# Scores in four banks, folded queries in two halves, and a last output product from f16 halves, in the second attention layer

### Which function is being tuned?

```python
q_hk = (hidden_q @ Wq.T).reshape(b, s, H, K)                  # s = 112, H = 16, K = 128
q_big = jnp.einsum('bshk,hkq->bshq', q_hk, w_kc_q)
...
q_r = jnp.einsum('bshq,hqr->bhsr', q_big, W_qr)
k_r = jnp.einsum('bld,hdr->bhlr', kv_rope, W_kr)              # l = 375, d = 128
scores = jnp.einsum('bhsr,bhlr->bhsl', q_r, k_r)
attn = jax.nn.softmax(scores, axis=-1)
ctx_c = jnp.einsum('bhsl,bld->bhsd', attn, kv_rope)
ctx_lat = jnp.einsum('bhsd,hkd->bshk', ctx_c, w_kc_kv)
out = ctx_lat.reshape(b, s, H * K) @ Wo.T                     # then x + tanh(g) * out, layer norm, feed-forward
```

### What was edited?

In steps 4 and 7 each of the four heads' scores has a PSUM bank of its own, and no wait for the exponential; the order of TensorE's and VectorE's work in these steps is changed accordingly. The folded queries of step 4 are computed in two halves of two heads, in two banks, with copies and low halves of their own. The last group's output product is made from f16 halves: ScalarE and VectorE split the weight (scaled by 4) into high and low halves in step 7, into the first buffer of `wq`, and the latent product is split likewise. The dummies of step 4 go, those of step 7 are 6 instead of 10, and two of VectorE's weight conversions for the feed-forward go behind the norm.

```diff
+WO_SCALE = 4.0
-WARM_SOFTMAX = (10, 6)
+WARM_SOFTMAX = 6
...
+        wo16 = wq[:, 0].rearrange("p h c k -> p (h c k)").bitcast(F16)\
+            .rearrange("p (h i n) -> p h i n", h=HG, i=2)
+        lat16 = lat[:, 1].rearrange("p h s -> p (h s)").bitcast(F16)\
+            .rearrange("p (i h s) -> p i h s", i=2, h=HG)
...
+        def sc_bank(G, h):
+
+            if G == GROUPS:
+                return (0, 1, 2, 6)[h]
+            return (0, 1, 2, 5)[h] if G == 2 * GROUPS - 1 else SC[h % 2]
...
-            def qd_folded():
-
-                for terms in (((0, 0), (1, 0)), ((0, 1),)):
-                    for h in range(HG):
...
+            def qd_folded(half, terms):
+
+                for h in (2 * half, 2 * half + 1):
...
             def scores(G, h):
+                first = G == FOLDED and h < 2
+                if h == 0 and not first:
+                    pe.wait_ge(qd_high, G + 1)
+                if h == 0 and first:
+                    pe.wait_ge(qd_high0, 1)
+                if h == 2 and G == FOLDED:
+                    pe.wait_ge(qd_high, G + 1)
...
-                if h >= 2:
+                if h >= 2 and G not in (GROUPS, 2 * GROUPS - 1):
                     pe.wait_ge(exp_done, HG * G + h - 1)
...
+            def last_out():
+
+                pe.wait_ge(lat_out, 2 * GROUPS)
+                for bank, cols in OUT1:
+                    for i, k in ((0, 0), (0, 1), (1, 0)):
+                        if i == 1:
+                            pe.wait_ge(lat_low, 1)
+                        for h in range(HG):
+                            if cols.start == 0 and i == 0:
+                                pe.wait_ge((wo_high, wo_low)[k], h + 1)
+                            last = nc.tensor.matmul(ps[0:S, bank, cols], lat16[:, i, h],
+                                                    wo16[:, h, k, cols], start=False,
+                                                    stop=(i == 1 and h == HG - 1))
+                    last.then_inc(out_done, 1)
...
+            def first_scores_of_1():
+
+                scores(GROUPS, 0)
+                qd_folded(1, LATE)
+                scores(GROUPS, 1)
+                qh(GROUPS + 1, (0,))
+                scores(GROUPS, 2)
+                scores(GROUPS, 3)
+                qh(GROUPS + 1, (1, 2, 3))
+
+            def last_scores():
+
+                for h in range(HG):
+                    scores(2 * GROUPS - 1, h)
+                out_(2 * GROUPS - 2, (0, 1))
+                keep_warm(WARM_SOFTMAX, lat_bank(2 * GROUPS - 1))
+
+            def finish(G):
+
+                turn(G)
+                pv(G)
+                if G == GROUPS:
+                    qd_(G + 1)
+                else:
+                    out_(G - 1, (2,))
+                lat_(G)
                 if G == 2 * GROUPS - 1:
                     out_(G - 1, (3,))
...
-            qd_folded()
-            qh(GROUPS + 1, (0,))
+            EARLY, LATE = ((0, 0), (1, 0)), ((0, 1),)
+            qd_folded(0, EARLY)
+            qd_folded(0, LATE)
+            qd_folded(1, EARLY)
             for G in range(GROUPS, 2 * GROUPS):
                 step(G)
-            out_(2 * GROUPS - 1, (0, 1, 2, 3))
+            last_out()
...
+            def wo_halved(h):
+                if h == 0:
+                    act.wait_ge(wo_in[1], 16 * GROUPS)
+                    act.wait_ge(qh_done, qh_count(2 * GROUPS - 2))
+                nc.scalar.activation(wo16[:, h, 0], wo[:, 1, h], ACT.Copy,
+                                     scale=WO_SCALE).then_inc(wo_high, 1)
...
-            step(2 * GROUPS - 1, spread(w_high, 2 * CHUNKS - 4, 1, 0, 0, 0, 0))
+            step(2 * GROUPS - 1, [[], [], [(w_high, 2 * CHUNKS - 4)], [(wo_halved, 0), (wo_halved, 1)],
+                                  [(wo_halved, 2), (wo_halved, 3)]])
...
-                normalise(G, 0)
-                more(0)
-                maximum(G, 2)
-                normalise(G, 1)
-                maximum(G, 3)
-                normalise(G, 2)
+                if G in (GROUPS, 2 * GROUPS - 1):
+                    more(0)
+                    maximum(G, 2)
+                    normalise(G, 0)
+                    maximum(G, 3)
+                    normalise(G, 1)
+                    normalise(G, 2)
...
+            def wo_rest(h):
+                dve.wait_ge(wo_high, h + 1)
+                low_half(wo16[:, h, 1], wo[:, 1, h], wo16[:, h, 0], WO_SCALE).then_inc(wo_low, 1)
...
-                step(G, [[], [], lows[0:2] if G > GROUPS else [], [], lows[2:5], lows[5:8]]
-                     if G < 2 * GROUPS - 1 else [[], [], lows[0:2], [], [], lows[2:4]])
+                step(G, [[(folded_low, 1)] if G == GROUPS else [], [],
+                         lows[0:2] if G > GROUPS else [], [], lows[2:5], lows[5:8]]
+                     if G < 2 * GROUPS - 1 else
+                     [[], [], lows[0:2], [(wo_rest, 0), (wo_rest, 1)],
+                      [(wo_rest, 2), (wo_rest, 3)], []])
+            dve.wait_ge(lat_out, 2 * GROUPS)
+            low_half(lat16[:, 1].rearrange("p h s -> p (h s)"), ps[:, lat_bank(2 * GROUPS - 1), 0:N],
+                     lat16[:, 0].rearrange("p h s -> p (h s)"), 1.0 / WO_SCALE).then_inc(lat_low, 1)
             add_attention(1)
             norm(2, 2)
             norm_out(2, xT16)
-            for i in range(4 * CHUNKS - 6, 4 * CHUNKS):
+            for i in range(4 * CHUNKS - 8, 4 * CHUNKS):
                 w_low(i)
```

More of the change, by code:

```diff
@@ L177, in flamingo @@
         TRB = (0, 1, 6)
+        QDB2 = 3
         QBB0 = ((3, 4, 5), (0, 1, 6))
@@ L222, in flamingo @@
                              "qd_high", "pv_out", "lat_out")]
+        qd_done0, qd_high0, qd_out0 = [
+            sem("folded_" + n) for n in ("qd_first_half", "qd_high_first", "qd_out_first")]
         rope_mul, rope_add = sem("rope_mul"), sem("rope_add")
@@ L243, in flamingo @@
             sem("wq_v_" + n) for n in ("high", "low", "kept", "high_on_pool")]
+        wo_high, wo_low, lat_low = [sem(n) for n in ("wo_high_half", "wo_low_half", "lat_low_half")]
         xn_high, xn_high2, xn_low, xn_copied = [
@@ L569, in fold @@
                 last.then_inc(fold_done, 1)
-            def qd_folded():
-                for terms in (((0, 0), (1, 0)), ((0, 1),)):
-                    for h in range(HG):
[L575 to L582, removed]
+            def qd_folded(half, terms):
+                for h in (2 * half, 2 * half + 1):
+                    if terms[0] == (0, 0):
+                        if h == 2:
+                            pe.wait_ge(fold_low, 1)
+                        else:
+                            pe.wait_ge(fold_parted, h + (h < 2))
+                    for i, k in terms:
+                        for c in range(DK):
+                            if h == 0:
+                                if i == 0 and k == 0 and c == 0:
@@ L583, in qd_folded @@
                                     pe.wait_ge(xn_high, 1)
-                                if h == 0 and i == 0 and k == 0 and c == DK // 2:
+                                if i == 0 and k == 0 and c == DK // 2:
                                     pe.wait_ge(xn_high2, 1)
-                                if h == 0 and k == 1 and c % 2 == 0:
+                                if k == 1 and c % 2 == 0:
                                     pe.wait_ge(xn_low, c // 2 + 1)
[L588 to L592, removed]
@@ L593, in qd_folded @@
-                last.then_inc(qd_done, 1)
-            def scores(G, h):
+                            at = (h % 2) * S
+                            last = nc.tensor.matmul(ps[:, (QDB, QDB2)[half], at:at + S],
+                                                    wq16[:, FOLDED % 2, h, i, c], xn16[:, k, c],
+                                                    start=(h % 2 == 0 and i == 0 and k == 0 and c == 0),
+                                                    stop=(h % 2 == 1 and k == 1 and c == DK - 1),
+                                                    skip_group_check=True)
@@ L596, in scores @@
+                if terms[0] == (0, 1):
+                    last.then_inc((qd_done0, qd_done)[half], 1)
+            def scores(G, h):
+                first = G == FOLDED and h < 2
[5 more added lines that the diff above has]
+                    pe.wait_ge(qd_high, G + 1)
                 if h == 0:
-                    pe.wait_ge(qd_high, G + 1)
@@ L606, in scores @@
                     if h == 0 and i == 1:
+                        pe.wait_ge(*((qd_out0, 1) if first else (qd_out, G + 1)))
+                    if h == 2 and i == 1 and G == FOLDED:
                         pe.wait_ge(qd_out, G + 1)
-                    last = nc.tensor.matmul(ps[0:S, SC[h % 2], 0:L],
+                    last = nc.tensor.matmul(ps[0:S, sc_bank(G, h), 0:L],
                                             qd16[:, i, at:at + S], kvT16[:, k],
@@ L685, in step @@
                                     ((0,), (1,), (2, 3)), ((), (), ()))[G]
+                if G == GROUPS:
```

(42 more changed lines are left out.)

### What did one profiled run look like?

How to read it: one execution, slowest core, us unless ns; L and a number is a source line. 1 busy time by engine, 2 the same in 40 slices (tenths; PEclk the granted TensorE clock), 3 DMA queues, 4 the chain that set the end, 5 groups by cost and what they waited for, 6 DMA issues and landing times.

```text
span 205.3 us, 3915 instructions; the slowest of 8 cores (202.5 to 205.3 us)
## 1 busy us (share of the span) xinstructions
PE 190.9 (93%) x1573; PEld 153.4 (75%) x1573; DVE 132.9 (65%) x291; ACT 111.0 (54%) x224; POOL 37.3 (18%) x45
## 2 busy tenths in 40 slices
PE   8899997999899999899969898999999999998994
PEld 8698794886678674676849687878868877677984
DVE  2237379369658969797758843669887986907503
ACT  2012355464266638589456652378695786472910
POOL 0105004000324336046486131000000000001000
PEclk9999999999999999999999999999999999999999
DMA  4899999999999999999999997989936205110001
GB/s 96 204 384 309 335 329 328 338 349 343 340 349 338 336 344 325 314 284 211 318 316 347 341 342 273 271 244 329 321 137 209 49 11 193 22 26 0 3 0 46
DMA packets 10278, 49.56 MB, mean 241 GB/s; under 512 B 1284, under 2 KB 1892, under 8 KB 6292
## 3 DMA queue, kind: packets, MB, share of 16 engines
q1 hardware_dynamic: 10260, 49.31, 75.0%
HBM read 49.08 MB, written 0.23 MB: 240 GB/s over the span
## 4 chain that ended last, share of the span: by engine, by line
issue 33%; PE 32%; DVE 15%; DMA 12%; ACT 2%; POOL 2%; SPq 1%; POOLq 0%; DVEq 0%
DMA wq<-in_wq 12%; PE ps L462 6%; DVE roped L1174 5%; PE ps L863 3%; PE ps L505 3%; PE ps L608 3%; PE ps L851 3%; DVE probT L1127 2%; DVE stat L1195 2%; PE ps L647 2%; DVE mxn L1160 2%; PE ps L521 1%; PE ps L489 1%; PE ps L554 1%; DVE prob L1167 1%
## 5 line engine op out<-in xcount | busy, mean ns | idle before, releaser
L661 PE MATMUL ps<-wo,lat 128*112 128x384 f32 (+2 forms) x104 | 31.3, 432 | 0.2 <-ACT lat L886 0.2
L462 PE MATMUL ps<-xnT,wq 128*128 128x112 f32 x224 | 29.5, 281 | 0.5 <-DMA wq<-in_wq 0.3
L462 PEld LDWEIGHTS ps<-xnT,wq 128*128 128x128 f32 x224 | 28.2, 196 | 1.6 <-DMA wq<-in_wq 1.0
L879 ACT ACTIVATE prob<-ps,mxn 112x375 f32<-112x375 f32 x32 | 18.3, 572 | 18.5 <-DVE mxn L1160 18.4
L1160 DVE TENSOR_REDUCE mxn<-ps 112x1 f32<-112x375 f32 x32 | 17.3, 545 | 12.2 <-PE ps L608 11.7
L744 PE MATMUL ps<-ones 128*128 128x128 f32 x148 | 21.4, 303 | 1.3 <-POOL half_neg L1441 1.0
L661 PEld LDWEIGHTS ps<-wo,lat 128*112 128x112 f32 x104 | 15.9, 177 | 8.4 <-issue 2.2
L1455 POOL TENSOR_SCALAR ffn<-ffn 128x1024 bf16<-128x1024 int32 x16 | 17.1, 1078 | 27.2 <-ACT ffn L943 25.1
L744 PEld LDWEIGHTS ps<-ones 128*128 128x128 f32 x148 | 19.9, 216 | 1.8 <-POOL half_neg L1441 1.0
L608 PE MATMUL ps<-kvT,qd 128*112 128x375 f16 x96 | 21.0, 328 | 0.3
L1127 DVE SCALAR_TENSOR_TENSOR ffn<-ffn 128x512 f16<-128x512 f32 x32 | 20.2, 685 | 0.4
(11 more groups left out here) (151 smaller groups left out, 301.6 us busy)
## 6 DMA issues: line engine op xcount, KB each, us to landing
ffn<-in_ffn SPq DMA_DIRECT2D x16, 1024.0 KB, 19.5
wo<-in_wo SPq DMA_DIRECT2D x8, 1024.0 KB, 16.0
wq<-in_wq SPq DMA_DIRECT2D x7, 1024.0 KB, 13.6
kcq<-in_kcq SPq DMA_DIRECT2D x7, 768.0 KB, 17.1
qrkr<-in_qrkr SPq DMA_DIRECT2D x4, 640.0 KB, 21.5
kckv<-in_kckv SPq DMA_DIRECT2D x8, 256.0 KB, 16.3
qrkr<-in_qrkr SPq DMA_DIRECT2D x4, 512.0 KB, 11.6
wq<-in_wq SPq DMA_DIRECT2D x4, 256.0 KB, 8.4
```

The costliest lines, as they stand in the source:

```text
L462: last = nc.tensor.matmul(ps[:, qh_bank(G, h), h * S:(h + 1) * S], wq[:, G % 2, h, c], xnT[:, c], start=(c == 0), stop=(c == DK - 1))
L661: last = nc.tensor.matmul(ps[0:S, bank, cols], lat[:, G % 2, h], wo[:, G % 2, h, cols], start=(first and h == 0), stop=(final and h == HG ...
L879: nc.scalar.activation(prob[0:S, h, :], ps[0:S, SC[h % 2], 0:L], ACT.Exp, bias=mxn[0:S, h:h + 1], accum_out=rsum[0:S, h:h + 1]).then_inc(e ...
```

### How long did it take before?

| quantity | value |
|---|---|
| time, median of 3 runs | 209.8 us (208.89 to 209.95) |
| the profiled execution: its time, its span | 207.51 us, 205.3 us |
| spans of the 8 cores | 202.5 to 205.3 us |
| TensorE busy | 190.9 us, 93% of the span |
| VectorE, ScalarE busy | 132.9 us (65%), 111.0 us (54%) |
| granted TensorE clock | 9 tenths or more in all of 40 slices |
| one maximum (VectorE) | 545 ns |
| one exponential (ScalarE) | 572 ns |
| one scaling of probabilities (VectorE) | 429 ns |
| 224 query products on TensorE (32 a group) | 29.5 us |
| one f16 conversion of 128 x 1024 (ScalarE) | 1049 ns |
| one low half of 128 x 512 (VectorE) | 685 ns |

### What was expected?

The prediction took a chain through TensorE, ScalarE and VectorE, not transfers, to set the end at three places of the second layer; gains of 0.6 + 0.7 + 0.7 = 2.0 us of 209.8 gave 207.8 us, range 206.3 to 209.4.

### Faster or slower?

The edit saved 2.6% of the run time.

The changed kernel took 203.3 us (median of 6 runs, 202.35 to 204.27) against 208.62 us of the kernel before (6 runs, 207.3 to 209.95): a ratio of 0.974, with a 95% interval of 0.968 to 0.980, so 4.2 to 6.6 us less. The profiled execution took 204.16 us, its span is 202.3 us.

The account below looks back on a forecast made before the run.

Parts of the forecast that it names:

- first step: Second layer: folded queries in halves let the transposes begin near 134.7 instead of 135.30, 0.6 us gained.
- last step: Second layer, scores to transposes: new order and 12 records of dummies end at 174.8 instead of 175.60, put at 0.7 us gained.
- last output product: First output bank: four f32 heads at about 2.7 us become twelve f16 products at about 2.0, 0.7 us gained.
- TensorE's work from the first scores to the transposes: First step: four heads of scores at 0.64 us, last 8 folded products 0.4, 32 query products at 0.13; 7.2 us.
- VectorE's end: First step: four maxima and four normalisations from about 128.3 and one low half, ready at about 134.5.
- The start of the first scores: First step: 40 of the 48 folded products stand ahead of the first scores, put at about 127.55.
- the new limit: Last step: TensorE and its dummies, up to 174.8, set the end, with VectorE done near 174.4.
- The way to the other side: Weight splittings at 1049 ns each overflow ScalarE's waits by 0.8 us, product waits 1.3 more for VectorE's low halves; 210.7 us.

### Why was the prediction right in direction and too small?

The prediction was 207.8 us, a gain of 2.0, as a sum of 0.6 us in the second layer's first step, 0.7 in its last step and 0.7 in the last output product. Measured were 203.3 us against 208.62, and by the traces gains of 1.80, 1.77 and 0.82 us, 4.39 in all: the first step, from the norm's transposes to its own, went from 10.86 to 9.06 us, the last step, from its first scores to its transposes, from 6.76 to 4.99, and the time from there to VectorE's sum on the first output bank from 8.90 to 8.08. The direction and the places were right; two of the three gains were put far too small.

The main cause of the gain is that in the first and the last step the scores of the four heads now follow each other closely while fewer dummy products stand ahead of the transposes; the whole gain takes both. With fewer dummies alone in the kernel before, both steps kept their length (10.86 and 6.77 us) and TensorE merely sat idle for the probabilities, 1.42 us in the first step. With the scores in a row and whole folded queries, but the old 6 dummies, the first step took 10.48 us; without them it took 9.33. In the last step the new order with the old 10 dummies took 5.88 us, 0.88 less than before, and with 6 dummies 4.99. Before, VectorE's softmax was stretched, because scores stood behind query and output products, and the dummies lay in that time. Once the scores go first, VectorE is done early, and the dummies left in TensorE's queue count: six cost 1.15 us in the first step, four 0.89 in the last.

The first step. The prediction put TensorE's work from the first scores to the transposes at 7.2 us, with 0.64 us a head of scores and 0.13 us a record of query products, and VectorE's end 0.2 us before that. These two terms are the step that failed; both were far too long. By the starts of the rows TensorE's work took 5.86 us: 1.93 for the four heads, 0.39 for the last folded products and 3.54 for the 32 records of query products (16 products in f32, two records each): 0.87 for the first 8 and 2.67 for the other 24, as where dummies stand behind them. The 0.64 us is the length of a row of three products, and it reaches into the time in which the next row already runs: from start to start it is 0.48 us. That tail must be counted once a stream, not once a row. VectorE was put at 134.5 in the trace of the kernel before, which is 10.1 us after the norm's transposes; it was done after 9.00, as it took 5.33 us from its first maximum and not 6.2. The prediction gives no sum for the 6.2 us, so which part of them was too large stays open. The transposes began 6.06 us after the first scores, 0.20 us after TensorE's work, since they waited for VectorE: VectorE and not TensorE set the end. With TensorE's price alone put right, VectorE's end at 134.5 would still have held the gain of this step to 0.8 us against the measured 1.80. The start of the first scores was right: foreseen 3.1 us after the norm's transposes, measured 3.00. The two halves that brought this start forward were worth little, though: with the folded queries whole again the step took 9.33 us, 0.27 more than 9.06. An earlier start of the first scores isn't an earlier end of the softmax, as the later scores then stand behind folded and query products again.

The last step. The prediction had 2.6 + 1.9 + 1.4 us on TensorE from the first scores to the transposes, and expected TensorE with its dummies to be the new limit. The limit was right: VectorE was done 4.74 us after the first scores, and the transposes started after 4.99 without a wait. The size failed by the same two terms. By the starts, the twelve score products took 1.92 us, two heads of output 1.73 and the dummies 1.34, and VectorE, put at 5.6 us after the first scores, needed 4.74. Two slips are in the working as well: two heads at 0.91 us are 1.8 and not 1.9, and from 175.60 to 174.8 is 0.8 and not 0.7. Four banks were needed for part of the gain: with two banks and an order arranged for them the step took 5.63 us.

The Trainium skill's page "TensorE: Matmul & The Clock Gate" (section "Step-by-step: what each phase is for") says that a product's drain overlaps the next one's fill, so that the distance between two products of a stream is about the cycles of its columns. The trace agrees: 160 ns from start to start over twelve score products of 375 columns, while each is recorded with a length of 321 to 325 ns, whose end is modelled; 375 columns at the granted 2.4 GHz are 156 ns. The Trainium skill's page "Perfetto Trace Analysis" (section "Matmuls") advises rotating independent groups of products through different PSUM banks. Four banks instead of two, with the order that they allow, were worth 0.64 us in the last step of this kernel and nothing in the first, where with two banks the one wait for a bank fitted into the 0.20 us that TensorE had to spare.

The last product. The prediction priced four f32 heads on the first bank at 2.7 us and twelve f16 products at 2.0, a gain of 0.7, and the mechanism and the size held: by the starts of the single records the heads took 2.64 us and the twelve products 1.95, and with the f32 product put back alone, the time from the transposes to the sum was 8.80 us against 8.08, so 0.72. The 2.0 was called paced like the scores, but at the 0.64 us for three products that priced the two steps above, twelve would have cost 2.6 and the gain would have been 0.1. So the size is right by a pace that the rows named there do not give, and in this the hit is partly luck. The other 0.10 us of the 0.82 belong to the stage ahead, whose transposes have their first weights loaded in advance when they no longer wait for probabilities.

The way to the other side was that ScalarE's splitting of the weight would overflow its waits and make the time 210.7 us. It didn't come: two splits took 1.14 us, within the wait of 1.30 us, and ScalarE still idled 0.26 us ahead of the latent copy. Nor did the product wait for VectorE's low halves: its first twelve products came 0.16 us apart, without a gap.

What isn't settled: the stages make 4.39 us and the timed difference has an interval of 4.2 to 6.6 us. The part ahead of the second layer spreads over more than 2.5 us between the cores, and whether the change does anything there isn't shown. Nor was it tried whether two banks would do in the first step with whole folded queries too; with halves they do. VectorE's own order of maxima and scalings, which changed with that of the scores, was never put back by itself, and in the last step the four banks and the order that they allow were put back together; what each gives alone isn't shown.

### What carries over to other kernels?

Price a queue of matrix products by the distance from the start of one row to the start of the next in a stretch without waits, never by adding up the lengths of rows: here the prices by lengths were 1.0 to 1.3 us too long for 5.0 and 5.9 us of work. Price the other engine's chain with the same care: here VectorE's end was put 0.8 to 1.1 us too late, which would have hidden much of the gain even with TensorE priced right. Filler products are free only as long as another engine ends later; after a change that speeds that engine up, count each of them again (four cost 0.89 us here), and test filler and order together: fewer dummies alone gave nothing, and the order with all its dummies 0.38 and 0.88 us of 1.53 and 1.77. When a softmax on another engine sets the end, put all its inputs first and the independent products behind them; starting the first input earlier helps little while the later ones stay behind other work.

### What did the runs show of the hardware that was not expected?

Most stages of the second layer repeat to 0.02 us on all cores at a granted clock of 0.99 or more, over runs on different chips (the first step 9.05 to 9.06 us, the last 4.98 to 4.99), while the part ahead of it spreads over 2.3 to 4.0 us between those cores of one execution. A change of 0.1 us, which no timed comparison here could show, is thus read from one trace.

In the changed kernel a load came into sight: the stretch from the first step's transposes to the last step's scores was 33.53 to 33.54 us on all cores before, and 34.09 us on one core and 33.76 and 33.59 on two others after. On the first of these a query product's weight load waited 0.6 us for the weights to land, on the second 0.3 us. Whether the shorter first step brought this about isn't shown.
